# A layer of state-space mixing and routed experts on one core: the filling, the first turn and the end of the pipeline rearranged

## The chip, the cores and the metric

The kernel runs on one core of a Trainium2 chip. The metric is the device time of one execution in microseconds, as the median of several runs. The engines are TensorE (PE in the profile), VectorE (DVE), ScalarE (ACT), GpSimd (POOL) and SyncE (SP, which issues most DMAs).

## The reference

The input is 32 images of 16 x 16 positions with 64 channels, 256 tokens an image. Two steps with residual sums follow one another:

```
u   = layernorm(x)                              # over 64 channels
V, B, C, dt = split(u @ W_in)                   # 128, 16, 16, 8 columns; dt = softplus(dt + bias)
KV  = einsum(B, V * dt * A)                     # over the 256 tokens of an image; 8 heads, 16 x 16
y   = C @ KV + D * V
x   = x + (layernorm(y) * gamma + beta) @ W_out
t   = layernorm(x)
w   = softmax of the two largest of t @ Wg + bg # the other 6 of 8 experts have weight 0
x   = x + sum over 8 experts of w_e * (gelu(t @ W1_e + b1_e) @ W2_e + b2_e)   # hidden size 256
```

## The kernel before

Four images (8 tiles of 128 tokens) are a group; there are 8 groups. All engines are programmed by hand: each has a list of instructions in a fixed order, and semaphores are waited for in that order. A function of each engine does one step for one group.

A group g passes through these steps. **In**: statistics, centring and scaling of x (VectorE `stats_in`, `centre_in`, `scale_in`; GpSimd `scales_in` for the inverse root, `add_bw` for a constant added to x), a split into two 16-bit halves side by side, transposes on TensorE (`transposes`, L669), copied by ScalarE (`copy_ut`). **V**: `vbd_of` (L706) in three parts, copied by `copy_vbd`; `step_inputs`, `softplus`, `steps` make dt, and `scale_v` (L1107) multiplies V with it. **K**: `kv_of` (L732) sums B times V over the tokens. For groups 0 to 2 (`FULL_K = 3`, L213) it does so in fp32, 16 matmul passes; from group 3 on in three products of 16-bit parts, 24 matmuls, for which VectorE makes `split_b` (b_hi, b_lo) and v_lo (L1118); the high half of V is read in place. `kg_of` and `rg_of` turn K into one matrix an image, to which `add_constant` adds the D part, split again by `low_rg`. **Y**: `y_of` (L782) for each image; ScalarE `squares` sums the squares and copies the output columns; `inner_variance`, GpSimd `inner_scales`, and the mix into x1 (`finish_mix`; for group 0 `finish_first_mix` on VectorE). **Router**: `ffn_stats`, `ffn_centre`, `scales`, `ffn_scale`, `ffn_split` on VectorE and GpSimd, `flip` (L799) on TensorE, `flip_out`, `logits_of`, `top_two`, `tanh_of`, `gate_weights`, `flip_gates`, `copy_wdt`; SP stores the gates to DRAM and loads them back, spread over the partitions, 16 loads a group. **Experts**: `first_products` (L811) of two units an expert in 16-bit parts, `gelu` on ScalarE, `second_product` (L828) in fp32, `weigh` on VectorE, the sums of experts on GpSimd (the last two of the last group on VectorE), `flip_sum`, `add_x`, and a store.

The order is that of a software pipeline. `fill()` of each engine brings group 0 up to its experts, group 1 to y and group 2 to V. Then `turn(g)` runs the 8 experts of group g, and places between them, by the expert's number p, router and mix of g+1, K and y of g+2, V of g+3 and the input of g+4. In the first turn there are no second products of a group before. At present the filling also holds the transposes and the copy of group 3 (`transposes(3)`, `copy_ut(3)`) and `tanh_of(0)` ahead of the first GELU, and on VectorE `add_constant(1)` ahead of `ffn_scale(0)`. PSUM has 8 banks of 512 columns; `shared` are banks 6 and 7, which most steps use in turn, so that many waits are for a bank to be read.

At the end, the last three second products, VectorE's `weigh`, the sums of experts 6 and 7, four transposes, `add_x` and one store of the group stand one behind the other.

## Time and profile before

| | |
|---|---|
| Runs | 319.7 us median of 3 (318.37 to 321.48) |
| Profiled execution | 320.04 us, span 318.2 us from first to last instruction |
| TensorE | busy 288.0 us, 91% of the span |
| VectorE, ScalarE, GpSimd | 227.5, 213.6, 153.2 us |
| Mean granted clock of TensorE | 0.971 of the full clock |

A timeline row gives start, duration, engine, line of the kernel, operation, operands, and in brackets how long the engine had idled before it and for whom. The chain of waits is the chain of work that ended last, followed back from the last instruction; its rows give start, duration and what ran. Busy shares are averages over stretches with different limits, so the stretches are read one by one.

### The profile page before, as it was taken

The page shows a single profiled execution, that of the slowest core. Times are in us where ns is not written, and L with a number is a line of the kernel's source. Part 1 is how long each engine was busy: PE and PEld are TensorE (multiplying, and loading weights), DVE is VectorE, ACT ScalarE, POOL GpSimd, SP SyncE. Part 2 cuts the span into 40 slices and gives each one's busy share as a digit, 9 for nine tenths or more (in the row PEclk, how much of TensorE's full clock was granted, in tenths as well). Part 3 has the DMA queues.
Part 4 walks back from the last instruction along what each step waited for, and adds up shares of the span by engine and source line. Part 5 has one row for each costly group of instructions (what it writes and reads, how often), then busy time and mean ns, then how long its engine had stood idle before and what let it go on. Part 6 is the DMA issues. An engine that isn't in the chain of part 4 may idle for free.

```text
span 318.2 us, 6243 instructions
## 1 busy us (share of the span) xinstructions
PE 288.0 (91%) x2092; PEld 126.0 (40%) x2092; DVE 227.5 (72%) x714; ACT 213.6 (67%) x418; POOL 153.2 (48%) x125
## 2 busy tenths in 40 slices
PE   0588749999999999999999999999999999899992
PEld 0577735533343334333443344342434223232330
DVE  4786688399959896998789896887767475921324
ACT  1345249797769777987778787976667666567550
POOL 5240700746783199607980598237802680432070
PEclk9999678799999999999999999999999999999999
DMA  3980000191271017201460136211810062128011
GB/s 83 211 187 2 1 0 3 33 210 27 62 175 36 2 54 173 79 0 40 106 153 9 35 104 134 33 34 45 195 32 27 26 175 79 34 65 195 11 33 33
DMA packets 48047, 23.35 MB, mean 73 GB/s; under 512 B 6912, under 2 KB 47504, under 8 KB 48016
## 3 DMA queue, kind: packets, MB, share of 16 engines
q1 hardware_dynamic: 47136, 22.92, 29.9%
q8 instruction: 16, 0.26, 0.3%
q10 hardware_dynamic: 880, 0.05, 0.2%
q14 instruction: 15, 0.12, 0.1%
HBM read 20.59 MB, written 2.36 MB: 72 GB/s over the span
## 4 chain that ended last, share of the span: by engine, by line
PE 73%; ACT 11%; DVE 8%; issue 5%; DMA 1%; POOL 1%; DVEq 0%; ACTq 0%; POOLq 0%
PE bank L837 31%; PE bank L823 23%; ACT h L594 4%; PE bank L728 4%; PE bank L794 3%; PE bank L749 3%; PE bank L762 2%; ACT L524 2%; ACT sq L560 2%; PE bank L808 1%; PE bank L778 1%; DVE hw L1221 1%; DVE wd L1224 1%; ACT L528 1%; PE bank L754 1%
## 5 line engine op out<-in xcount | busy, mean ns | idle before, releaser
L594 ACT ACTIVATE h<-bank,b_c 128x1024 f32<-128x1024 f32 x128 | 136.2, 1113 | 42.5 <-PE bank L823 41.9
L837 PE MATMUL bank<-h,w_s 128*64 128x512 f32 x512 | 123.5, 604 | 0.0
L1234 DVE SCALAR_TENSOR_TENSOR wy<-bank,b_c,gb 128x512 f32<-128x512 f32 x64 | 47.6, 747 | 45.3 <-PE bank L837 45.2
L823 PE MATMUL bank<-xt,w_hi 64*128 64x512 f16 x512 | 77.6, 382 | 1.4 <-ACT h L594 1.0
L277 POOL TENSOR_TENSOR acc<-acc,wy 128x512 f32<-128x512 f32 x46 | 65.8, 1430 | 14.3 <-DVE wy L1234 11.8
L837 PEld LDWEIGHTS bank<-h,w_s 128*64 128x64 f32 x512 | 31.2, 136 | 52.9 <-issue 50.8
L277 POOL TENSOR_TENSOR acc<-wy 128x512 f32<-128x512 f32 x8 | 10.1, 1268 | 86.8 <-PE bank L873 82.1
L823 PE MATMUL bank<-xt,w_lo 64*128 64x512 f16 x256 | 48.8, 378 | 0.0
L823 PEld LDWEIGHTS bank<-xt,w_hi 64*128 64x128 f16 x512 | 19.4, 95 | 45.0 <-ACT h L594 19.8
L961 DVE BATCH_NORM_STATS2 st<-x 128x6 f32<-128x64 f32 x128 | 17.7, 211 | 19.5 <-POOL x L411 15.6
L400 POOL TENSOR_TENSOR rstd_y<-veps_y,neg_half 128x8 f32<-128x8 f32 x8 | 13.2, 1644 | 29.1 <-DVE veps_y L1178 28.7
L823 PEld LDWEIGHTS bank<-xt,w_lo 64*128 64x128 f16 x256 | 12.6, 95 | 15.4 <-issue 0.6
L387 POOL TENSOR_TENSOR x<-x,bw 128x512 f32<-128x512 f32 x8 | 14.5, 1814 | 8.3 <-ACT bw L479 8.3
L374 POOL TENSOR_TENSOR rstd<-veps,neg_half 128x8 f32<-128x8 f32 x8 | 14.4, 1798 | 6.8 <-DVE veps L975 5.8
L560 ACT ACTIVATE sq<-bank 128x128 f32<-128x128 f32 x64 | 17.1, 280 | 0.6 <-PE bank L794 0.3
L395 POOL TENSOR_TENSOR rstd<-veps,neg_half 128x8 f32<-128x8 f32 x8 | 13.6, 1697 | 6.8 <-DVE veps L975 6.8
L508 ACT ACTIVATE v<-bank 128x384 f32<-128x384 f32 (+1 forms) x24 | 11.0, 460 | 8.1 <-PE bank L728 7.8
L498 ACT COPY ut<-bank 128x1024 f16<-128x1024 f16 x8 | 8.1, 1017 | 12.0 <-PE bank L681 12.0
L794 PE MATMUL bank<-rg,ut 128*128 128x192 bf16 x64 | 15.3, 279 | 0.3 <-DVE rg_lo L1158 0.3
L681 PE MATMUL bank<-ident,us 128*128 128x128 f16 x64 | 6.2, 255 | 10.1 <-DVE us L1064 10.1
L794 PE MATMUL bank<-rg_lo,ut 128*128 128x192 f16 x64 | 15.0, 273 | 0.0
L728 PE MATMUL bank<-vbd_hi,ut 128*128 128x152 f16 x64 | 13.3, 272 | 1.2 <-ACT ut L498 1.1
(129 smaller groups left out, 424.5 us busy)
## 6 DMA issues: line engine op xcount, KB each, us to landing
gb<-gates_dram SPq DMA_DIRECT2D x128, 128.0 KB, 4.8
out_dram<-out_s SPq DMA_DIRECT2D x8, 256.0 KB, 2.3
w<-in_L_ffn_W_dram SPq DMA_DIRECT2D x2, 512.0 KB, 6.2
x<-in_x_dram SPq DMA_DIRECT2D x2, 256.0 KB, 3.3
x<-in_x_dram SPq DMA_DIRECT2D x1, 512.0 KB, 4.0
w_s<-in_L_ffn_W_dram SPq DMA_DIRECT2D x1, 512.0 KB, 7.2
gates_dram<-wdt SPq DMA_DIRECT2D x8, 32.0 KB, 1.8
w_vbd<-in_L_conv_W_in_dram SPq DMA_DIRECT2D x2, 36.0 KB, 2.9
```

Source lines behind the costliest of these rows:

```text
L277: eng.tensor_tensor(acc[:, :], first[:, :], wy[e % WBUFS][:, :], ALU.add).then_inc(S["acc_added"], 1)
L374: pool.tensor_tensor(rstd[:, :], veps[:, :], neg_half[:, :], ALU.pow).then_inc(S["rstd_ready"], 1)
L387: pool.tensor_tensor(xg, xg, bw[:, :].unsqueeze(1).to_broadcast([P, TILES, C]), ALU.add).then_inc(S["xbw_ready"], 1)
L395: pool.tensor_tensor(rstd2[:, :], veps2[:, :], neg_half[:, :], ALU.pow).then_inc(S["rstd2_ready"], 1)
L560: ins = act.activation(sq[:, j, :], yo_p(g, b)[:, j * RG:j * RG + D_INNER], ACT.Square, accum_out=ssq[:, t:t + 1])
L594: act.activation(h32[c % BUFS][:, :], z_p[c % 2][:, :], ACT.Gelu, bias=b1_c[:, c:c + 1], scale=1.0 / WSCALE).then_inc(S["h_ready"], 1)
L728: ins = pe.matmul(vbd_p(g, part)[:, t - t0, :], ut[g % 3][:, t * P:(t + 1) * P], w[:, :], start=(t == t0 and w is vbd_hi), stop=True, skip ...
L794: ins = pe.matmul(yo_p(g, b)[:, j * RG:(j + 1) * RG], ut[g % 3][:, t * P:(t + 1) * P], w[:, b * RG:(b + 1) * RG], start=(j == 0 and w is r ...
L823: ins = pe.matmul(z_p[c % 2][:, k * HALF:(k + 1) * HALF], w[rows, c * P:(c + 1) * P], xt[g % 2][rows, part * HALF:(part + 1) * HALF], star ...
L837: ins = pe.matmul(y_p[e % 2][k * C:(k + 1) * C, :], w2_s[:, c, :], h32[c % BUFS][:, k * HALF:(k + 1) * HALF], start=(c == HALVES * e), sto ...
L961: ins = dve.bn_stats(s[:, t, :], src[:, t * C:(t + 1) * C])
L1234: dve.scalar_tensor_tensor(out=wy[e % WBUFS][:, :], in0=y_p[e % 2], scalar=b2_c[:, e:e + 1], in1=gb[e][:, :], op0=ALU.add, op1=ALU.mult).t ...
```

## The change

K of group 0 is made of 16-bit parts as from group 3 on (FULL_K becomes the pair of groups 1 and 2), with `split_b(0)` and v_lo(0) on VectorE in the filling. In the filling `ffn_split(0)` and `flip(0)` (into bank 3) go ahead of group 1's `add_constant` and `rg_of`; V of group 2 goes ahead of `kg_of(1)`; the input scaling of group 2, the statistics of group 3, and GpSimd's add_bw(0) and scales_in(3) go later. The transposes of group 3, their copy and `tanh_of(0)` go into the first turn, where V of group 3 already is; the turn gets an order of its own on TensorE, ScalarE and VectorE. The transposes of group 4 use bank 6. At the end, the last second product, its weighing, its sum, the transposes, the residual sum and the store go in two halves of 256 columns.

```diff
-        FILL_V, FILL_Y, FULL_K = 3, 2, 3
+        FILL_V, FILL_Y, FULL_K = 3, 2, (1, 2)
+        last_y = [y_p[(EXPERTS - 1) % 2], z_p[0]]
+        last_sum = [shared[1], shared[0]]
+        CHUNK = HALF // 2
+        def splits(g):
+            return 1 if g == 0 else g + 1 - len(FULL_K)
...
@@ SP
-            store(GROUPS - 1)
-            sp.wait_ge(S["out_done"], 16 * GROUPS)
+            for part in range(2):
+                sp.wait_ge(S["out_ready"], GROUPS + part)
+                sp.dma_start(out_v[GROUPS - 1][:, part::2], by_image(flat(out_s))[:, part::2]
+                             ).then_inc(S["out_done"], 16)
+            sp.wait_ge(S["out_done"], 16 * (GROUPS + 1))
@@ GpSimd, fill
                 scales_in(1)
+                scales_in(2)
                 add_bw(0)
-                scales_in(2)
                 inner_scales(0)
-                scales_in(3)
                 pool.wait_ge(S["x1_ready"], 1)
                 add_bw(1)
                 scales(0)
+                scales_in(3)
@@ ScalarE, fill
                 copy_kvt(1)
-                copy_vbd(2, 0)
+                for part in range(3):
+                    copy_vbd(2, part)
                 copy_kg(1)
-                copy_vbd(2, 1)
-                copy_vbd(2, 2)
                 high_w1(1)
+                softplus(2)
                 flip_out(0)
-                softplus(2)
                 gelu_tables()
                 for b in range(IMAGES):
                     squares(1, b)
-                copy_ut(3)
-                tanh_of(0)
+            def first_turn():
+                for p in range(EXPERTS):
+                    if p == 3:
+                        copy_vbd(3, 1)
+                    if p == 4:
+                        copy_vbd(3, 2)
+                    if p == 6:
+                        squares(2, 1)
+                    if p == 7:
+                        squares(2, 3)
+                    gelu(0, HALVES * p)
+                    if p == 5:
+                        squares(2, 0)
+                        flip_out(1)
+                    if p == 7:
+                        tanh_of(1)
+                    gelu(0, HALVES * p + 1)
+                    if p == 0:
+                        copy_ut(3)
+                        tanh_of(0)
+                    if p == 1:
+                        copy_vbd(3, 0)
+                        copy_wdt(0)
+                    if p == 2:
+                        copy_kvt(2)
+                    if p == 3:
+                        copy_kg(2)
+                    if p == 4:
+                        softplus_tables()
+                        softplus(3)
+                        gelu_tables()
+                    if p == 6:
+                        squares(2, 2)
             def turn(g):
+                if g == 1:
+                    copy_wdt(1)
...
@@ TensorE, fill
                 kv_of(1)
-                vbd_of(2, 0)
+                for part in range(3):
+                    vbd_of(2, part)
                 kg_of(1)
-                vbd_of(2, 1)
-                vbd_of(2, 2)
+                flip(0)
                 rg_of(1)
-                flip(0)
                 pe.wait_ge(w_split, 1)
                 logits_of(0)
                 for b in range(IMAGES):
                     y_of(1, b)
-                transposes(3)
+            def first_turn():
+                for p in range(EXPERTS):
+                    first_products(0, p, True)
+                    if p == 0:
+                        transposes(3)
+                    if p == 1:
+                        vbd_of(3, 0)
+                        flip_gates(0)
+                    if p == 2:
+                        kv_of(2)
+                    if p == 3:
+                        kg_of(2)
+                    if p == 4:
+                        pe.wait_ge(S["vbd_sbuf"], 3 * FILL_V + 3)
+                        rg_of(2)
+                    if p == 5:
+                        y_of(2, 0)
+                        flip(1)
+                    if p == 6:
+                        y_of(2, 2)
+                        logits_of(1)
+                    if p >= BEHIND:
+                        second_product(0, p - BEHIND)
+                    if p == 2:
+                        vbd_of(3, 1)
+                    if p == 3:
+                        vbd_of(3, 2)
+                    if p == 5:
+                        y_of(2, 1)
+                    if p == 6:
+                        y_of(2, 3)
+                    if p == 7:
+                        transposes(4)
+                        flip_gates(1)
@@ TensorE, end
+            def last_second_product():
+                g, e = GROUPS - 1, EXPERTS - 1
+                pe.wait_ge(S["h_ready"], UNITS * GROUPS)
+                pe.wait_ge(S["wy_ready"], EXPERTS * g + e - 1)
+                for part in range(2):
+                    for c in range(HALVES * e, HALVES * (e + 1)):
+                        for k in range(2):
+                            ins = pe.matmul(last_y[part][k * C:(k + 1) * C, 0:CHUNK], w2_s[:, c, :],
+                                            h32[c % BUFS][:, k * HALF + part * CHUNK:k * HALF + (part + 1) * CHUNK],
+                                            start=(c == HALVES * e), stop=(c == HALVES * e + 1),
+                                            skip_group_check=True)
+                    ins.then_inc(S["mm2_done"], 1)
+            def last_flip_sum():
+                for part in range(2):
+                    pe.wait_ge(S["acc_added"], added(GROUPS - 1, EXPERTS - 1) + part)
+                    if part == 0:
+                        pe.wait_ge(S["out_ready"], GROUPS - 1)
+                    for q in range(2):
+                        ins = pe.transpose(last_sum[part][:, q * P:(q + 1) * P],
+                                           acc[:, part * CHUNK + q * P:part * CHUNK + (q + 1) * P], ident[:, :])
+                    ins.then_inc(S["flipped"], 1)
...
@@ VectorE, fill
                 step_inputs(0)
+                split_b(0)
                 finish_weights()
                 steps(0)
                 scale_v(0)
                 stats_in(2)
                 centre_in(2)
                 low_w1(0)
-                scale_in(2)
                 add_constant(0)
                 low_rg(0)
+                scale_in(2)
                 low_half(2)
                 step_inputs(1)
-                stats_in(3)
                 inner_variance(0)
                 steps(1)
                 scale_v(1)
                 finish_first_mix()
                 ffn_stats(0)
                 ffn_centre(0)
-                add_constant(1)
-                centre_in(3)
+                split_router_weights()
                 ffn_scale(0)
                 ffn_split(0)
+                step_inputs(2)
+                stats_in(3)
+                add_constant(1)
                 low_rg(1)
-                step_inputs(2)
-                split_router_weights()
+                centre_in(3)
                 scale_in(3)
                 low_half(3)
                 top_two(0)
                 steps(2)
                 gate_weights(0)
                 scale_v(2)
                 low_w1(1)
+            def first_turn():
+                dve.wait_ge(b2_loaded, 32)
+                inner_variance(1)
+                for p in range(2, EXPERTS):
+                    if p >= 3:
+                        weigh(0, p - 3)
+                    if p == 2:
+                        ffn_stats(1)
+                        ffn_centre(1)
+                    if p == 3:
+                        ffn_scale(1)
+                        ffn_split(1)
+                    if p == 4:
+                        step_inputs(3)
+                        add_constant(2)
+                        low_rg(2)
+                    if p == 5:
+                        split_b(3)
+                        stats_in(4)
+                        steps(3)
+                    if p == 6:
+                        centre_in(4)
+                        scale_in(4)
+                        top_two(1)
+                    if p == 7:
+                        gate_weights(1)
+                        scale_v(3)
@@ VectorE, end
+            def weigh_last(part):
+                g, e = GROUPS - 1, EXPERTS - 1
+                cols = slice(part * CHUNK, (part + 1) * CHUNK)
+                dve.wait_ge(S["mm2_done"], EXPERTS * GROUPS + part)
+                dve.wait_ge(gb_loaded[e], 32 * GROUPS)
+                dve.wait_ge(S["acc_added"], added(g, e - WBUFS))
+                dve.scalar_tensor_tensor(out=wy[e % WBUFS][:, cols], in0=last_y[part][:, 0:CHUNK], scalar=b2_c[:, e:e + 1],
+                                         in1=gb[e][:, cols], op0=ALU.add, op1=ALU.mult).then_inc(S["wy_ready"], 1)
+            def add_last(part):
+                g, e = GROUPS - 1, EXPERTS - 1
+                cols = slice(part * CHUNK, (part + 1) * CHUNK)
+                dve.wait_ge(S["wy_ready"], EXPERTS * GROUPS + part)
+                dve.wait_ge(S["acc_added"], added(g, e - 1) + part)
+                dve.tensor_tensor(acc[:, cols], acc[:, cols], wy[e % WBUFS][:, cols],
+                                  ALU.add).then_inc(S["acc_added"], 1)
+            def add_last_x(part):
+                g = GROUPS - 1
+                dve.wait_ge(S["flipped"], GROUPS + part)
+                if part == 0:
+                    dve.wait_ge(S["out_done"], 16 * g)
+                by_half = "p (k q c) -> p q k c"
+                qs = slice(2 * part, 2 * part + 2)
+                dve.tensor_tensor(flat(out_s).rearrange(by_half, k=2, c=C)[:, qs],
+                                  last_sum[part][:, 0:CHUNK].rearrange("p (q k c) -> p q k c", k=2, c=C),
+                                  group_of(x1, g, TILES * C).rearrange(by_half, k=2, c=C)[:, qs],
+                                  ALU.add).then_inc(S["out_ready"], 1)
...
-                    for e in range(EXPERTS - BEHIND - 1, EXPERTS):
+                    for e in range(EXPERTS - BEHIND - 1, EXPERTS - 1):
                         weigh(g, e)
-                    for e in range(EXPERTS - LATE, EXPERTS):
-                        add_expert(dve, g, e)
-                    add_x(g)
+                    add_expert(dve, g, EXPERTS - 2)
+                    for part in range(2):
+                        weigh_last(part)
+                        add_last(part)
+                    for part in range(2):
+                        add_last_x(part)
```

## Rows read from the trace of the kernel before

**Rows 1.** Stretches: us from:to, length, busy us (count) by engine, granted clock, DMA.

```profile
46.00:50.60 4.60, 3.90 (x40) 3.57 (x40) 4.28 (x33) 4.54 (x20) 0.00 (x0) 0.50 0.00 0
...
58.00:60.00 2.00, 2.00 (x12) 1.04 (x13) 0.17 (x2) 0.80 (x3) 1.72 (x2) 0.50 0.07 16
...
84.59:118.44 33.85, 33.60 (x267) 13.58 (x265) 28.25 (x87) 26.89 (x52) 19.89 (x15) 1.00 0.29 72
```

**Rows 2.** ScalarE's timeline, end of the filling and first GELUs.

```profile
48.31 0.28 ACT L560 ACTIVATE sq<-bank 128x128 f32<-128x128 f32 x1
...
51.12 1.03 ACT L498 COPY ut<-bank 128x1024 f16<-128x1024 f16 x1
...
52.13 2.14 ACT L594 ACTIVATE h<-bank,b_c 128x1024 f32<-128x1024 f32 x2
```

**Rows 3.** Chain of waits in the first turn: start, us, what.

```profile
69.88 0.51 PE bank L794 x4
...
74.58 1.87 PE bank L837 x8
76.45 1.40 PE bank L823 x12
...
84.66 1.40 PE bank L823 x12
```

**Rows 4.** Chain of waits: K, rg and flip in the filling; K of group 3.

```profile
18.75 3.35 PE bank L749 x16
...
39.82 1.16 PE bank L778 x8
...
44.47 1.05 PE bank L808 x8
...
90.33 0.69 PE bank L754 x24
```

**Rows 5.** VectorE's timeline in the filling.

```profile
15.92 0.22 DVE L1042 TENSOR_TENSOR jw<-gw,bank 128x64 f32<-128x64 f32 x1 [0.30 <-PE bank L692]
...
17.00 1.22 DVE L1111 TENSOR_TENSOR v<-v,da 128x1024 f32<-128x1024 f32 x1
...
25.57 0.96 DVE L1150 TENSOR_TENSOR rg<-bank,rg_const 128x768 f32<-128x768 f32 x1 [1.28 <-PE bank L778]
...
41.07 0.96 DVE L1150 TENSOR_TENSOR rg<-bank,rg_const 128x768 f32<-128x768 f32 x1 [3.78 <-PE bank L778]
...
42.54 0.68 DVE L990 TENSOR_TENSOR xf<-xc,rstd 128x512 f32<-128x512 f32 x1
```

**Rows 6.** VectorE's timeline in the first turn.

```profile
55.45 0.17 DVE L1178 TENSOR_SCALAR veps_y<-ssq 128x8 f32<-128x8 f32 x1
...
59.83 1.12 DVE L961 BATCH_NORM_STATS2 st<-x 128x6 f32<-128x64 f32 x8 [4.21 <-POOL x L411]
...
63.48 1.68 DVE L990 TENSOR_TENSOR xf<-xc,rstd 128x512 f32<-128x512 f32 x1 [0.73 <-POOL rstd L395]
...
68.86 0.96 DVE L1158 TENSOR_TENSOR rg_lo<-rg 128x768 f16<-128x768 f32 x1
```

**Rows 7.** Groups of instructions: v_lo, busy us, mean ns, idle before.

```profile
L1118 DVE TENSOR_TENSOR v_lo<-v 128x1024 f16<-128x1024 f32 x5 | 10.9, 2177 | 0.2
```

**Rows 8.** GpSimd's timeline: scales of group 0, add_bw in the first turn.

```profile
36.77 2.03 POOL L395 TENSOR_TENSOR rstd<-veps,neg_half 128x8 f32<-128x8 f32 x1 [0.62 <-DVE veps L975]
...
63.35 2.94 POOL L387 TENSOR_TENSOR x<-x,bw 128x512 f32<-128x512 f32 x2
```

**Rows 9.** Timeline of all engines at the end.

```profile
306.47 5.37 PE L837 MATMUL bank<-h,w_s 128*64 128x512 f32 x24
...
312.55 1.48 DVE L277 TENSOR_TENSOR acc<-acc,wy 128x512 f32<-128x512 f32 x2
...
314.78 0.69 DVE L1243 TENSOR_TENSOR out_s<-bank,x 128x512 f32<-128x512 f32 x1 [0.75 <-PE bank L873]
```

**Rows 10.** DMA issues: KB each, us from issue to landing.

```profile
out_dram<-out_s SPq DMA_DIRECT2D x8, 256.0 KB, 2.3
```

More of the change, by code:

```diff
@@ L502, in copy_vbd @@
                 act.wait_ge(S["vbd_psum"], 3 * g + part + 1)
-                if part == 0 and g - 2 >= FULL_K:
-                    act.wait_ge(S["b_split"], g - 1 - FULL_K)
+                if part == 0 and g > FILL_V + 1:
+                    act.wait_ge(S["b_split"], splits(g - 2))
                 if part == 0 and g > 1:
@@ L653, in turn @@
                     gelu(g, HALVES * p + 1)
-                    if p == 1 and g == 0:
-                        copy_wdt(0)
                     if p == 0 and has(c):
@@ L719, in vbd_of @@
                 if part == 1 and g == FILL_V:
-                    pe.wait_ge(S["ut_sbuf"], 4)
-                if part == 2 and g == FILL_V:
                     pe.wait_ge(S["wdt_sbuf"], 1)
+                if part == 1 and g == FILL_V + 1:
+                    pe.wait_ge(S["wdt_sbuf"], 2)
                 if part == 2 and g >= FILL_V:
@@ L945, in turn @@
                 if g == GROUPS - 1:
-                    for e in range(EXPERTS - BEHIND, EXPERTS):
+                    for e in range(EXPERTS - BEHIND, EXPERTS - 1):
                         second_product(g, e)
-                    flip_sum(g)
+                    last_second_product()
+                    last_flip_sum()
             fill()
```

53 lines of the change are left out of this document (31 added, 22 removed).

## The prediction

> **What bounds the kernel now.** I read four views in this order. The stretches say which engine is full: in a steady turn TensorE is busy 33.60 of 33.85 us at the full clock [rows 1], so no time comes out of turns 1 to 7 unless TensorE work goes away, and the change takes none there. The chain of waits and the engines' timelines then show the three places where TensorE is not the limit: the filling, most of the first turn, and the end. The first GELU starts at 52.13 [rows 2] and turn 1's first products at 84.66 [rows 3]; what the change gains ahead of the end is how much earlier that second instant comes. A profile of this kernel is 320.04 us with a span of 318.2; the median of three runs is 319.7, 0.3 less, and I take the gain off the median.
>
> **K of group 0 in 16-bit parts.** Removed: 16 fp32 matmul passes, 3.35 us [rows 4], which end at 22.10. Added: 24 16-bit ones, which took 0.69 us for a later group [rows 4]; the clock of the filling is in part half of the full one [rows 1], so the ends are 0.69 and 1.38, and I take 0.9. On VectorE come split_b (two small instructions) and v_lo. split_b lies in front of a 0.30 us wait for TensorE [rows 5]; it is free at best, and no dearer than the 0.96 us of low_rg [rows 6], which is six times as wide, so 0.7 net of that wait at worst; I take 0.1. v_lo takes 2.18 us in every turn [rows 7], but low_rg, the same kind of subtraction over 768 columns, takes 0.96, hence 1.28 for 1024. I take 1.28, because GpSimd's next instructions wait for statistics that VectorE makes only after v_lo (its add_bw(0) now stands behind scales_in(2)). v(0) ends at 18.22 [rows 5]; plus 0.1, 1.3 and 0.9, K ends at 20.5 instead of 22.1: **1.6 earlier**. All the dear ends together give 0.4 later, the cheap ones 1.9 earlier. The Trainium skill's page "SBUF — State Buffer", section "Who interferes with whom", says that a VectorE operation with two SBUF inputs and a GpSimd operation reading SBUF exclude each other for a whole instruction. By that rule v_lo alone is the 1.28 and the 2.18 is waiting; read from the row alone, the shift would be 0.7 and the total 0.9 worse.
>
> **Its split and its flip ahead.** These 1.6 us pass down group 0's path (rg_sum, which waited 1.28 us for TensorE [rows 5], y, squares, mix, statistics) to scales(0), which ended at 38.80 [rows 8] and will end at 37.2. Moving stats_in(3) and scales_in(3) back keeps VectorE and GpSimd free for it. At present ffn_scale(0) stands behind add_constant(1), which sat idle for 3.78 us until 41.07 [rows 5]; now it starts as soon as the scales are there, and its 1.9 us with the split (42.54 to 44.47 [rows 4, 5]) end at 39.1 instead of 44.47. flip(0) follows at once, 1.05 us, then rg_of(1), 1.16 [rows 4], which was ready earlier and now queues behind the flip: add_constant(1) starts at 41.45, 0.4 later than at present; it and low_rg(1) take 0.96 each [rows 5, 6], so y_of(1) starts at 43.4. Its first image takes 0.9 at half clock (0.51 at full [rows 3]), the four squares 2.8 (48.31 to 51.12 [rows 2]), so squares end at 47.1. transposes(3) and copy_ut(3) no longer stand ahead of the first GELU, nor does tanh_of(0). The first products, from 46.0, need 1.4 at half clock for one unit; **the first GELU starts at 47.4, 4.7 earlier**.
>
> **The first turn, in its own order.** What left the filling is paid here. Two GELUs (2.14) and copy_ut(3) (1.03) [rows 2] now run ahead of tanh_of(0), which ends at 50.7 against about 52.1 at present. Behind it on VectorE, in order, are gate_weights(0), scale_v(2), low_w1(1) and inner_variance(1): 3.3 us to veps_y at 55.45 [rows 6], so at 53.9 now. The lead has shrunk to 1.5. The next 14.4 us to the end of low_rg(2) at 69.82 [rows 6] run through GpSimd's mix (VectorE idles 4.21), its scales, and ffn_scale and ffn_split, stretched by two add_bw of 2.94 us [rows 8]; none of it is shortened. The new order puts weigh(0,0) into the wait for the scales, and step_inputs(3) and weigh(0,1) ahead of add_constant(2): 0.5 net. low_rg(2) ends at 68.8 and y_of(2,0) starts there, 1.0 earlier than 69.88. Softplus(3) waits for that step_inputs too, and GELUs 10 and 11 behind it on ScalarE, by 1.1 us; what TensorE does meanwhile covers it.
>
> TensorE should reach y_of(2,0) at 66.8 if its clock is full. K2 starts at 53.5, when copy_vbd(3,0) behind GELU 3 lets it; then come three experts' first products (4.2) and three second products (5.6) [rows 3], and an estimated 3.5 for K2 itself, the rest of V3, kg and rg. So it waits 2.0 us, and 2.0 us of its slowness are covered. Behind y_of(2,0) the present kernel needs 14.78 us to turn 1 (69.88 to 84.66). Of these, one expert's first products (1.40) and one second product (1.87) [rows 3] are already done; flip(1), which stood ahead, comes after (0.5, half of flip(0)'s half-clock 1.05), and two images per expert wait for ScalarE's squares (0.2). That is 12.2: turn 1 starts at **81.0 instead of 84.66, 3.6 earlier**. The added waits: flip_gates(1) stands last, all of turn 1 queued behind it on TensorE, copy_wdt(1) first on ScalarE, the gate store and loads on SP; by the sum wd(1) is ready near 79.5, so it costs nothing, and if late it costs what it is late. copy_wdt(0) comes about 3.5 us earlier, so gates(0) are loaded by weigh(0,0). kv_of(2) stays fp32.
>
> **The end in two chunks.** The last three second products run 306.47 to 311.84 [rows 9]. The last is cut into halves of 256 columns in the same total time, the first half done about 0.9 early. At present VectorE weighs expert 7 and then makes both sums (to 314.03), then four transposes, add_x to 315.47, and the store [rows 9]. Now the sum of expert 6 and the first half's weigh and sum fit before or beside the second half: acc is done at 313.3, two transposes instead of four stand behind it, and the second half of add_x ends at 314.2, **1.25 earlier**. Two stores need two issues; the second follows the first by more than its issue time, and I give it the 2.3 us landing of the whole store [rows 10]. Ends: 0.3, if each half instruction costs nearly a whole one, and 1.9.
>
> **Sum.** 3.6 + 1.25 = 4.85: 319.7 − 4.85 = **314.9** (315.2 for a profile like the one shown).
>
> **Rivals.**
> 1. *TensorE, not VectorE's chain, sets the first turn* (the chain to low_rg(2) comes 2 us earlier, say by shorter add_bw collisions). Then the wait at y_of(2,0) vanishes: 314.9 − 2.0 = 312.9. For it: VectorE idles 4.21 on that chain. Against: nothing on GpSimd is shortened. Chance 0.13.
> 2. *The lead is lost in the collisions of VectorE and GpSimd.* ffn_scale took 1.68 and 0.68 [rows 5, 6] for one size. Two more such stretches of 1.3 (half of the 2.94) on v_lo(0), steps(3) or wd(1), all now on the path: 314.9 + 2.6 = 317.5. The variant that the 16-bit K saves nothing (shift 0 instead of 1.6) gives 316.5, and belongs here too. Chance 0.21.
> 3. *Slower: the clock.* TensorE is at half its clock, 1.2 GHz, from 46 to 50.6 and again from 58 to 60 [rows 1]. The first turn now starts earlier, on a filling with fewer matmuls, and its second and third experts wait for ScalarE. A microsecond of full-clock work at half clock costs one more. Covered are 2.0, and the gain is 4.85, so it decides from 6.9 us of such work on; should all 13.3 us between 53.5 and 66.8 run so, the time is 314.9 + 11.3 = 326. Against: from 53.5 on TensorE would have no gap ahead of y_of(2,0), and of today's like stretch the 2 us at 58 cost 1. Chance 0.08. The Trainium skill ("TensorE: Matmul & The Clock Gate", section "What's actually happening") holds that the throttled state is the default and that activity releases it, which the fall at 58 agrees with; by that rule gaps on TensorE speak against this change.
>
> The forecast has the rest, 0.58, and its own range is 313.3 to 316.5 (the K's ends, the end's 0.3 to 1.9).
>
> **Numbers.** About 1% (3.2 us) is what this kernel's runs can tell from no change, so faster means under 316.5. The forecast gives 0.54 of its 0.58 to that, rival 1 all, rival 2 little: 0.68. Slower has rival 3's 0.08. The same has 0.24. The range reaches from rival 1 with the cheap ends of K and of the stores, 312.0, to rival 2 with 1.3 us more at half clock, 318.8; a chance of about 0.2 lies outside.
>
> **What would show it.** K0's chain piece under 1.4 us and starting near 19.6; flip(0) near 39; first GELU near 47.4; veps_y(1) near 54; y_of(2,0) near 68.8, released by low_rg(2); turn 1 near 81; turns 1 to 7 unchanged at 33.8 and less; 1.2 us less from the last GELU to the end. I am wrong if v_lo(0) takes 2.2, if the clock row is at half after 54, or if TensorE waits for wd(1) ahead of turn 1.

## The result and the profile of the changed kernel

The changed kernel takes 318.01 us (median of 20 runs, 317.61 to 320.39); the kernel before took 319.76 us in the same series (20 runs, 318.37 to 321.48). The ratio is 0.995, with a 95% interval of 0.9933 to 0.9968: 1.75 us are gained where 4.85 were forecast. The profiled execution is longer than the median, 320.23 us with a span of 318.4. Two things in its trace go with that, and both are told below: TensorE's clock fell in its first turn, and its last store landed 1.6 us later than in most other executions with this end.

The early part went as forecast. The three rows are from the timelines of VectorE, TensorE and ScalarE (start, length, engine, line, operation, tiles, and in brackets the idle time before and what ended it):

```profile
18.24 1.23 DVE L1230 TENSOR_TENSOR v_lo<-v 128x1024 f16<-128x1024 f32 x1
...
39.04 1.03 PE L860 MATMUL bank<-ident,xs 128*128 128x128 f16 x8 [0.96 <-DVE xs L1253]
...
47.76 2.12 ACT L607 ACTIVATE h<-bank,b_c 128x1024 f32<-128x1024 f32 x2 [0.19 <-PE bank L875]
50.66 0.23 ACT L592 ACTIVATE half_tanh<-gap 128x8 f32<-128x8 f32 x1
```

v_lo(0) takes 1.23 us, flip(0) stands at 39.04, and the first GELU at 47.76 instead of 52.13 [rows 2]: 4.4 us of lead. Yet turn 1's first products start at 84.79, where the row of the stretch before starts at 84.59 [rows 1]. All of the lead is lost inside the first turn. From there on nothing differs: turn 1 has the same 33.60 us of TensorE work as before [rows 1], and from its start to the last second products it is 221.90 us (221.88 before).

```profile
66.30:70.80 4.50, 1.46 (x14) 0.48 (x12) 4.43 (x8) 2.25 (x5) 1.26 (x1) 1.00 0.71 183
70.80:75.20 4.40, 4.38 (x20) 1.79 (x20) 3.04 (x18) 3.61 (x8) 1.51 (x1) 0.61 0.03 7
...
84.79:118.65 33.86, 33.60 (x265) 13.58 (x265) 27.36 (x88) 27.04 (x53) 17.11 (x13) 1.00 0.31 75
```

These stretches have the columns of [rows 1]. In the first, TensorE is busy 1.46 of 4.50 us while VectorE is busy 4.43: VectorE is the limit. In the second the granted clock is 0.61, that is, mostly half of the full one. TensorE's timeline says what it waited for:

```profile
70.82 0.26 PE L844 MATMUL bank<-rg,ut 128*128 128x192 bf16 x1 [3.07 <-DVE rg_lo L1270]
...
72.04 3.24 PE L889 MATMUL bank<-h,w_s 128*64 128x512 f32 x8
...
84.56 0.30 PE L915 MATMUL bank<-ident,wd 128*64 128x128 f32 x1 [0.49 <-DVE wd L1336]
84.79 0.61 PE L875 MATMUL bank<-xt,w_hi 64*128 64x512 f16 x4
```

It stood 3.07 us for low_rg(2), made the next second product in 3.24 us instead of 1.94, and waited again, 0.49 us, for wd(1), the gates of group 1 that `gate_weights(1)` makes for `flip_gates(1)`. Both waits are for VectorE, whose timeline over the same time is the page to read:

```profile
54.45 0.17 DVE L1290 TENSOR_SCALAR veps_y<-ssq 128x8 f32<-128x8 f32 x1
...
62.89 1.69 DVE L1102 TENSOR_TENSOR xf<-xc,rstd 128x512 f32<-128x512 f32 x1
64.61 1.38 DVE L1251 CAST xs<-xf 128x512 f16<-128x512 f32 x1
66.03 0.69 DVE L1253 TENSOR_TENSOR xs<-xf,xs 128x512 f16<-128x512 f32 x1
...
67.55 1.26 DVE L1194 SCALAR_TENSOR_TENSOR zneg<-zdt 128x64 f32<-128x64 f32 x1
...
69.81 0.96 DVE L1270 TENSOR_TENSOR rg_lo<-rg 128x768 f16<-128x768 f32 x1
...
76.00 1.12 DVE L1095 SCALAR_TENSOR_TENSOR xc<-msum,x 128x512 f32<-128x512 f32 x1
77.21 1.59 DVE L1102 TENSOR_TENSOR u<-xc,rstd 128x512 f32<-128x512 f32 x1
...
82.94 1.17 DVE L1333 TENSOR_TENSOR hw<-hot,gate 128x64 f32<-128x64 f32 x1
...
84.28 0.22 DVE L1336 TENSOR_TENSOR wd<-hw 128x64 f32<-128x64 f32 x1
```

and beside it GpSimd's:

```profile
62.76 2.95 POOL L400 TENSOR_TENSOR x<-x,bw 128x512 f32<-128x512 f32 x2
67.46 1.26 POOL L287 TENSOR_TENSOR acc<-wy 128x512 f32<-128x512 f32 x1 [1.75 <-DVE wy L1346]
...
75.31 2.96 POOL L287 TENSOR_TENSOR acc<-acc,wy 128x512 f32<-128x512 f32 x2
...
82.77 1.27 POOL L287 TENSOR_TENSOR acc<-acc,wy 128x512 f32<-128x512 f32 x1 [1.04 <-DVE wy L1346]
```

Laid side by side, each stretched VectorE instruction has a GpSimd instruction beside it. zneg, over 64 columns, takes 1.26 us. It starts 0.09 us after GpSimd's first sum (67.46, 1.26 long) and ends 0.09 after it. hw at 82.94 (1.17; 0.23 for group 0) is beside the sum at 82.77, xf and the cast of xs (1.69 and 1.38) beside the two add_bw. The rule of the Trainium skill's page "SBUF — State Buffer", section "Who interferes with whom", is that VectorE and GpSimd share one port pair, which an instruction that needs it holds from start to end while the other engine's waits. The rows of zneg and hw bear this out.

Not all of these collisions are new. VectorE's timeline of the kernel before:

```profile
61.82 0.22 DVE L1082 SCALAR_TENSOR_TENSOR zneg<-zdt 128x64 f32<-128x64 f32 x1
...
65.19 1.37 DVE L1139 CAST xs<-xf 128x512 f16<-128x512 f32 x1
...
78.29 1.18 DVE L1221 TENSOR_TENSOR hw<-hot,gate 128x64 f32<-128x64 f32 x1
...
79.79 0.69 DVE L983 SCALAR_TENSOR_TENSOR xc<-msum,x 128x512 f32<-128x512 f32 x1
```

xf (1.68 [rows 6]), the cast and hw were as long then; zneg's collision is the change's own.

The end, from the timelines of TensorE, VectorE and SP's queue:

```profile
310.18 1.90 PE L936 MATMUL bank<-h,w_s 128*64 128x256 f32 x16
...
313.94 0.99 SPq L361 DMA_DIRECT2D out_dram<-out_s  x2
314.11 0.42 DVE L1387 TENSOR_TENSOR out_s<-bank,x 128x256 f32<-128x256 f32 x1 [0.20 <-PE bank L949]
```

The last second product, in halves, still takes 1.90 us, and add_x ends at 314.53. Before, it ended at 315.47 [rows 9], with the last second products starting 0.22 us earlier (306.47 against 306.69), so add_x comes 1.16 us earlier in the sequence. SP then waited 3.1 us for the stores here, 1.5 in eleven of the other thirteen executions profiled with this end, and 1.9 for the single store before.

### The profile page after: what moved, and what is told of

Same layout as the page of the kernel before. It is cut to its first block, busy times and chain, and to the rows that moved or that the text cites. A ratio compares the mean times of both kernels' runs of the same rounds, so it can differ in the third digit from the quotient of the medians.

```text
span 318.4 us, 6283 instructions
## 1 busy us (share of the span) xinstructions
PE 285.8 (90%) x2108; PEld 123.1 (39%) x2108; DVE 227.6 (71%) x720; ACT 213.9 (67%) x418; POOL 151.8 (48%) x125
## 4 chain that ended last, share of the span: by engine, by line
PE 57%; DVE 7%; ACT 7%; issue 4%; ACTq 0%; DVEq 0%
PE bank L889 27%; PE bank L875 20%; ACT h L607 4%; PE bank L844 2%; ACT L537 2%; PE bank L778 2%; DVE hw L1333 2%; DVE wd L1336 1%; PE bank L804 1%; PE bank L860 1%; PE bank L904 1%; PE bank L812 1%; ACT L541 1%; PE bank L925 1%; DVE out_s L1355 1%
## 5 line engine op out<-in xcount | busy, mean ns | idle before, releaser
L1346 DVE SCALAR_TENSOR_TENSOR wy<-bank,b_c,gb 128x512 f32<-128x512 f32 x63 | 46.8, 747 | 47.2 <-PE bank L889 46.4
L287 POOL TENSOR_TENSOR acc<-acc,wy 128x512 f32<-128x512 f32 x46 | 65.1, 1414 | 14.5 <-DVE wy L1346 11.8
L287 POOL TENSOR_TENSOR acc<-wy 128x512 f32<-128x512 f32 x8 | 10.1, 1268 | 84.1 <-PE bank L925 82.3
L521 ACT ACTIVATE v<-bank 128x384 f32<-128x384 f32 (+1 forms) x24 | 11.0, 457 | 10.7 <-PE bank L778 10.2
L731 PE MATMUL bank<-ident,us 128*128 128x128 f16 x64 | 5.8, 242 | 10.1 <-DVE us L1176 10.1
L844 PE MATMUL bank<-rg_lo,ut 128*128 128x192 f16 x64 | 14.3, 264 | 0.0
L400 POOL TENSOR_TENSOR x<-x,bw 128x512 f32<-128x512 f32 x8 | 13.5, 1693 | 1.7 <-DVE x L1283 1.7
```

The lines of the kernel that those rows point to most:

```text
L287: eng.tensor_tensor(acc[:, :], first[:, :], wy[e % WBUFS][:, :], ALU.add).then_inc(S["acc_added"], 1)
L400: pool.tensor_tensor(xg, xg, bw[:, :].unsqueeze(1).to_broadcast([P, TILES, C]), ALU.add).then_inc(S["xbw_ready"], 1)
L844: ins = pe.matmul(yo_p(g, b)[:, j * RG:(j + 1) * RG], ut[g % 3][:, t * P:(t + 1) * P], w[:, b * RG:(b + 1) * RG], start=(j == 0 and w is r ...
L1346: dve.scalar_tensor_tensor(out=wy[e % WBUFS][:, :], in0=y_p[e % 2], scalar=b2_c[:, e:e + 1], in1=gb[e][:, :], op0=ALU.add, op1=ALU.mult).t ...
```

## The experiments

All times are medians beside runs of the kernel before on the same chip, which gave 319.85 to 319.96 us. The table is for reading across: times in us; the columns behind the ratio are from the profiled execution of each kernel. veps_y(1) is the start of `inner_variance(1)`, the next two are the ends of low_rg(2) and of wd(1), "waits" are TensorE's for these two, and the last column, the start of the last three experts' second products, tells how much of the lead reached the end of the pipeline. The profiled executions of the changed kernel, e2, e9 and e13 were 2.2, 1.4, 1.1 and 0.8 us above their medians, so their last column is to be read with care. That of e3, at 321.73 us, lies 2.8 above its next one; the time of e3 is the median of the other nine (317.82 with it).

| kernel | time | ratio (95%) | veps_y(1) | low_rg(2) ends | wd(1) ends | waits | last products |
|---|---|---|---|---|---|---|---|
| before | 319.76 | 1 | 55.45 | 69.82 | 79.88 | 0.3, 0 | 306.47 |
| changed | 318.01 | 0.9933–0.9968 | 54.45 | 70.77 | 84.50 | 3.1, 0.5 | 306.69 |
| e1_old_end | 319.80 | 0.9973–1.0016 | 54.32 | 70.63 | 83.64 | 3.1, 1.4 | 305.84 |
| e2_k0_fp32 | 319.62 | 0.9973–1.0015 | 55.86 | 72.17 | 85.92 | 2.9, 0.5 | 308.11 |
| e3_rg_first | 317.18 | 0.9908–0.9963 | 54.23 | 68.86 | 83.18 | 1.4, 2.7 | 308.22 |
| e4_bw_fill | 315.73 | 0.9847–0.9909 | 54.10 | 68.49 | 81.51 | 1.1, 1.4 | 303.69 |
| e5_defer | 316.65 | 0.9871–0.9919 | 53.64 | 69.96 | 83.70 | 3.1, 0 | 305.20 |
| e6_rg_defer | 315.85 | 0.9851–0.9894 | 54.59 | 69.21 | 83.54 | 1.4, 1.3 | 304.21 |
| e7_bw_rg_defer | 313.94 | 0.9793–0.9844 | 54.17 | 66.86 | 81.20 | 0, 0 | 301.87 |
| e8_bw_rg_tanh_defer | 314.24 | 0.9801–0.9846 | 54.70 | 67.39 | 81.71 | 0, 0 | 302.44 |
| e9_before_k0_end | 318.18 | 0.9912–0.9956 | 54.38 | 68.76 | 79.67 | 0.3, 0 | 307.10 |
| e10_tanh_early | 315.81 | 0.9856–0.9908 | 52.09 | 68.68 | 81.70 | 1.6, 1.4 | 303.86 |
| e11_bw_rg_defer2 | 313.63 | 0.9791–0.9840 | 53.97 | 66.66 | 81.00 | 0, 0 | 301.51 |
| e12_sp3_first | 317.66 | 0.9920–0.9975 | 54.03 | 70.35 | 83.38 | 1.2, 0.9 | 305.54 |
| e13_rg_tanh_defer | 314.40 | 0.9795–0.9853 | 52.60 | 67.22 | 81.53 | 0, 0 | 302.00 |
| e14_gate_best | 313.48 | 0.9768–0.9821 | 52.59 | 67.10 | 81.43 | 0, 0 | 301.74 |

### The parts of the change

**e1_old_end: the old end back.**

```diff
-                    for e in range(EXPERTS - BEHIND, EXPERTS - 1):
-                        second_product(g, e)
-                    last_second_product()
-                    last_flip_sum()
+                    for e in range(EXPERTS - BEHIND, EXPERTS):
+                        second_product(g, e)
+                    flip_sum(g)
```

(and likewise on VectorE and SP).

> The changed kernel (318.0 us, 0.995 of the kernel before) with the end as it was: one second product of 512 columns, one weigh, one add_x, one store. Theory of the prediction: the chunks are worth 1.25 us, so this takes 319.2 and stands at 0.999 of the kernel before. Rival: VectorE is 1.2 us earlier, but in the profile after, the two stores end as late as the one did, so the end gains nothing: 318.0, 0.995.

It is back at 319.80 us, level with before: the new end is worth 1.8 us by the medians. From the start of the last products to the end of the span it is 11.73 us before, 11.76 here, and 10.1 in e4 (313.8 less 303.69): 1.63, that is 1.16 on VectorE and some 0.4 by the shorter wait for the last store. Without the new end, then, the filling and the first turn together gained nothing that can be measured.

**e2_k0_fp32: K of group 0 in fp32 again.**

```diff
-        FILL_V, FILL_Y, FULL_K = 3, 2, (1, 2)
+        FILL_V, FILL_Y, FULL_K = 3, 2, (0, 1, 2)
```

(without split_b(0)).

> The changed kernel with K of group 0 in fp32 again and no split_b(0); all else as changed. If the shift of 1.7 us of the first GELU passes whole through VectorE's chain to turn 1, this takes 319.7, 1.000 of the kernel before. If the first turn is set by something that the filling does not move, or if the lead is swallowed by waits, it stays at 318.0, 0.995. In the profile veps_y(1) should be at 56.1 instead of 54.45.

319.62 us, 1.6 slower than the changed kernel, and veps_y(1), low_rg(2) and wd(1) all come 1.4 later. In the new orders the shift of K passes down whole.

**e9_before_k0_end: the kernel before with these two parts only,** its orders of the filling and the first turn kept (the edits of e1 and e2, the other way round).

> The kernel before with only two parts of the change: K of group 0 in 16-bit parts, and the end in two chunks. The orders of the filling and of the first turn are those of before. The runs e1 and e2 put each of the two at 1.5 to 1.8 us. Theory (both pass here too, and the new orders of the filling and the first turn together lose what is missing to the 1.75 us of the whole change): 316.3 to 317.0, faster than the changed kernel. Rival (the earlier K is only worth something because of the new orders; here the wait for the statistics of groups 1 to 3 hides it): 318.0 to 318.5.

318.18 us, as fast as the whole change, so the rival is nearer: of its 1.78 us the end explains 1.63. The seven executions run from 317.15 to 319.24, three of them near 317.2, so how much of K is lost here is not known to better than about 1 us. In the profiled one the shift of K is there (low_rg(2) ends 1.06 earlier than before), and TensorE takes it back:

```profile
67.91 0.61 PE L818 MATMUL bank<-ident,xs 128*128 128x128 f16 x8 [1.74 <-DVE rg L1184]
...
69.25 3.59 PE L847 MATMUL bank<-h,w_s 128*64 128x512 f32 x8
```

TensorE now reaches flip(1) ahead of VectorE, waits 1.74 us, and then makes a second product in 3.59 us, most of it at half its clock (granted clock 0.50 from 70 to 72). Against the kernel before less the end's 1.63 (318.3 us), the new orders without the earlier K (e2) are 1.3 us slower, and with it they are level with e9. So the new orders make K's shift count, and by these medians lose about as much of their own.

### What holds VectorE's chain

**e3_rg_first: step_inputs(3), add_constant(2) and low_rg(2) ahead of weigh(0,1).**

```diff
                 for p in range(2, EXPERTS):
+                    if p == 4:
+                        step_inputs(3)
+                        add_constant(2)
+                        low_rg(2)
                     if p >= 3:
                         weigh(0, p - 3)
```

(and not behind it).

> The changed kernel with step_inputs(3), add_constant(2) and low_rg(2) ahead of weigh(0,1) on VectorE in the first turn. Theory A (VectorE's chain to low_rg(2) sets the first turn, and weigh(0,1) wakes a sum on GpSimd that holds up the zneg of step_inputs by 1.1 us): low_rg(2) ends 1.7 earlier, TensorE waits 1.3 instead of 3.1 ahead of y_of(2,0), turn 1 starts 1.7 earlier and up to 1.6 more if the clock then does not fall; 316.3, 0.989, or less. Rival B (the transposes and the copy of group 3 on TensorE and ScalarE, paid in the first turn, set it): no change, 318.0.

weigh(0,1) no longer wakes GpSimd's first sum ahead of zneg, which takes 0.22 us again, and low_rg(2) ends at 68.86, 1.9 earlier. The time falls by less. Of the nine executions besides the profiled one, five took 316.78 to 317.18 us and four 318.45 to 318.98, that is 1 us less than the changed kernel or nearly 1 more: theory A had 316.3 or less, rival B 318.0. TensorE's waits in the profiled execution (engine, line, released by: us in all, times, longest):

```profile
PE bank L915 <- DVE wd L1336: 2.7, 1, 2.7
PE bank L844 <- DVE rg_lo L1270: 1.4, 1, 1.4
```

The wait moved: 2.7 us for wd(1) instead of 0.5. In this execution the clock fell after it (granted clock 0.50 from 84.0 to 88.4). The five faster executions have a mean granted clock of 0.977 to 0.981, the four slower ones 0.964 to 0.972, so a fall of the clock may be what parts the two groups; that is not shown.

**e4_bw_fill: add_bw(2) and add_bw(3) of GpSimd at the end of the filling instead of in the first turn.**

```diff
                 scales_in(3)
+                add_bw(2)
+                add_bw(3)
...
-                    if p in (3, 4) and g == 0:
-                        add_bw(p - 1)
```

> The changed kernel with add_bw(2) and add_bw(3) on GpSimd at the end of the filling, where it idles from 42.9 on, instead of in the first turn, where they run beside ffn_scale(1) and ffn_split(1). Theory A: these two take 1.85 us instead of 3.8, low_rg(2) ends 1.9 earlier, turn 1 starts 1.9 earlier and more if the clock does not fall: 316.1, 0.989, or less. Rival B: no change, 318.0. The filling could lose up to 1.3 if add_bw blocks low_rg(1).

315.73 us, 2.3 less. The stretched pair on VectorE is gone, zneg's collision with the first sum is still there:

```profile
62.55 0.69 DVE L1102 TENSOR_TENSOR xf<-xc,rstd 128x512 f32<-128x512 f32 x1
63.28 0.43 DVE L1251 CAST xs<-xf 128x512 f16<-128x512 f32 x1
...
65.26 1.26 DVE L1194 SCALAR_TENSOR_TENSOR zneg<-zdt 128x64 f32<-128x64 f32 x1
```

**e10_tanh_early: tanh_of(0) between the first two GELUs.**

```diff
                     gelu(0, HALVES * p)
+                    if p == 0:
+                        tanh_of(0)
                     gelu(0, HALVES * p + 1)
                     if p == 0:
                         copy_ut(3)
-                        tanh_of(0)
```

> Only tanh_of(0) is moved: on ScalarE it stands between the first two GELUs instead of behind the second one and copy_ut(3), some 2 us earlier. If VectorE's chain from the tanh on sets the whole first turn (gate_weights(0), the mix, low_rg(2), wd(1)): 1.2 to 2 us faster, 316.0 to 316.8. Rival (the chain is set further down, by GpSimd or by the loads of the gates, or by TensorE): 317.5 to 318.0.

315.81 us, 2.2 less, from moving one instruction of 0.2 us:

```profile
47.32 1.11 ACT L607 ACTIVATE h<-bank,b_c 128x1024 f32<-128x1024 f32 x1 [0.39 <-PE bank L876]
48.34 0.20 ACT L592 ACTIVATE half_tanh<-gap 128x8 f32<-128x8 f32 x1
...
68.74 0.26 PE L845 MATMUL bank<-rg,ut 128*128 128x192 bf16 x1 [1.60 <-DVE rg_lo L1271]
...
81.75 0.30 PE L916 MATMUL bank<-ident,wd 128*64 128x128 f32 x1 [1.40 <-DVE wd L1337]
```

tanh_of(0) at 48.34 instead of 50.66 brings veps_y(1) 2.4, low_rg(2) 2.1 and wd(1) 2.8 us earlier. The chain from the tanh to wd(1) is the path through the changed kernel's first turn, and the change put two GELUs and a copy ahead of its head.

### What the end of the first turn waits for

**e5_defer: flip_gates(1) and copy_wdt(1) into turn 1.**

```diff
                     if p == 7:
                         transposes(4)
-                        flip_gates(1)
...
                     first_products(g, p, False)
+                    if p == 0 and g == 1:
+                        flip_gates(1)
```

(copy_wdt(1) behind turn 1's first GELU).

> flip_gates(1) and copy_wdt(1) move out of the end of the first turn into turn 1 (behind its first pair of matmul groups); all else as in the changed kernel. Theory (the wait for wd(1) at the end of the first turn sets when turn 1 starts, and an idle TensorE there can lose its full clock): the 0.5 to 1.4 us that TensorE waited for wd(1) go, and 0.5 to 1.5 us from the time: 316.5 to 317.5. Rival (something else sets turn 1, the 2.0 to 3.1 us ahead of y_of(2,0) are what counts): 318.0, no change.

316.65 us, 1.4 less. The wait for wd(1) is gone, although wd(1) ends as long after veps_y(1) as in the changed kernel (30.06 us for 30.05).

**e6_rg_defer: e3 and e5 together.**

> As the run before, and in addition low_rg(2) with its inputs stands ahead of weigh(0,1) on VectorE, as in the run e3_rg_first, where TensorE waited 2.7 us for wd(1). Theory: now both gains pass: 1.9 us from y_of(2,0) and the wait for wd(1), 315.0 to 316.3. Rival (the time that the earlier low_rg(2) wins is lost elsewhere, not at wd(1)): 317.0 to 318.0, as e3_rg_first.

315.85 us: 1.3 below e3 and 0.8 below e5. Both gains pass in part; of the wait for wd(1), 1.3 us are still there, as wd(1) at 83.54 is late even for its new place.

**e7_bw_rg_defer: e4 added.**

> As the run before, and in addition the two add_bw of GpSimd stand at the end of the filling, as in e4_bw_fill (315.7). Theory (collisions with GpSimd and the wait for wd(1) are separate losses): 1.5 to 2.5 us below e4_bw_fill, 313.2 to 314.3. Rival (both take away the same loss): 315.2 to 315.8.

313.94 us, as the theory had it. No wait for low_rg(2) or wd(1) is left after 62 us; what there is, is ScalarE's:

```profile
PE bank L875 <- ACT h L607: 0.6, 1, 0.6
```

**e11_bw_rg_defer2: flip_gates(1) one step further back,** behind vbd_of(4,0).

> e7_bw_rg_defer, with flip_gates(1) one step further back in turn 1, behind vbd_of(4,0), since TensorE still waited 1.2 us for wd(1) there. Theory (that wait is on the path): 0.5 to 1.2 us below e7, 312.8 to 313.4. Rival (ScalarE's GELUs set the start of turn 1 by now): 313.9, as e7.

313.63 us, 0.3 less and between the two expectations. The expectation rests on a misreading of mine: the 1.2 us at the line of flip_gates in e7 was flip_gates(0)'s wait for wd(0) at 52.04, since a line of a helper adds up its calls. With no wait for wd(1) left in e7 there was little to gain.

**e12_sp3_first: second_product(0,3) ahead of y_of(2,0),** into TensorE's hole.

```diff
                     if p >= BEHIND:
                         second_product(0, p - BEHIND)
+                    if p == 5:
+                        y_of(2, 0)
+                        flip(1)
```

(and not ahead of it).

> The changed kernel with second_product(0,3) ahead of y_of(2,0) and flip(1) on TensorE instead of behind them, so that 1.9 us of work stand in the 3.1 us in which TensorE waits for low_rg(2). If TensorE's work behind y_of(2,0) sets turn 1: 1.5 to 1.9 us faster, 316.2. If wd(1) at the end of VectorE's chain sets it: what is won turns into a longer wait for wd(1), up to 0.5 us faster at most, or slower by what weigh(0,3) now takes ahead of VectorE's chain; 317.5 to 318.3.

317.66 us, 0.35 less: work put into the hole is not won, since wd(1) ends at 83.38 all the same. TensorE then waits 0.8 us for ScalarE's copy of y and runs at half its clock for a while (granted clock 0.53 from 72 to 74), and still has 0.9 to wait for wd(1).

### Are the three losses one?

**e8_bw_rg_tanh_defer: e7 with the early tanh.**

> As the run before, and in addition tanh_of(0) stands on ScalarE between the first two GELUs, ahead of copy_ut(3) and the second GELU, so that gate_weights(0), low_w1(1) and inner_variance(1) come about 1.5 to 2 us earlier. If the head of VectorE's chain (the tanh) sets the time: 1 to 2 us below e7_bw_rg_defer. Rival: with both waits gone TensorE's own work bounds the first turn, or the gate loads bound weigh(0,0), and the time is that of e7 within 0.5 us.

314.24 us, no gain over e7. It does not settle the matter, since the tanh could not come early here:

```profile
49.42 0.21 ACT L592 ACTIVATE half_tanh<-gap 128x8 f32<-128x8 f32 x1 [0.53 <-DVE gap L1317]
```

gap(0) is at 49.21 instead of 47.22, as GpSimd's add_bw in the filling now run beside VectorE's work for group 3, which stands ahead of top_two(0). VectorE reaches the gates only at 51.19 (50.93 in the changed kernel), and veps_y(1) is at 54.70.

**e13_rg_tanh_defer: the early tanh, low_rg(2) ahead, flip_gates(1) as in e11, and nothing moved on GpSimd.**

> The changed kernel with three moves at once and no move on GpSimd: tanh_of(0) between the first two GELUs (e10), step_inputs(3), add_constant(2) and low_rg(2) ahead of weigh(0,1) (e3), and flip_gates(1) in turn 1 behind vbd_of(4,0) (e11). The two add_bw stay in the first turn. If the three losses are separate: e10's 315.8 less the 1.4 us that TensorE waited there for wd(1) and less up to 1.6 us that it waited for low_rg(2): 313.0 to 314.2. Rival (GpSimd's add_bw is what holds VectorE's chain, and without moving them the gains turn into a wait for wd(1) in turn 1): 314.8 to 315.8.

314.40 us (313.64 to 315.23), between the two. TensorE's waits for low_rg(2) and wd(1) are gone without touching GpSimd, so the rival's mechanism falls, but it buys no more than e7.

**e14_gate_best: add_bw(2) in the filling once gap(0) is there, add_bw(3) in turn 1.**

```diff
                 scales_in(3)
+                pool.wait_ge(S["gap_ready"], 1)
+                add_bw(2)
...
-                    if p in (3, 4) and g == 0:
-                        add_bw(p - 1)
+                    if p == 4 and g == 1:
+                        add_bw(3)
```

> As e13, and in addition the two add_bw leave the first turn in another way than in e4: add_bw(2) in the filling, but only once gap(0) is there, so that it doesn't hold up centre_in(3), scale_in(3) and top_two(0) as in e8, and add_bw(3) in turn 1. If collisions and the place of the tanh are separate losses: 1 to 2 us below e13 and e11, 311.8 to 312.8. Rival (with the waits for low_rg(2) and wd(1) gone TensorE's own work bounds the first turn, and earlier operands buy nothing): 313.2 to 313.8.

313.48 us, where the rival had it. Gone are the collisions with add_bw and that of zneg (hw still takes 1.17), but the step of e13 to low_rg(2) is not shorter (67.10 against 67.22), because weigh(0,0) now waits for the loads of the gates ahead of ffn_scale(1):

```profile
62.21 0.75 DVE L1350 SCALAR_TENSOR_TENSOR wy<-bank,b_c,gb 128x512 f32<-128x512 f32 x1 [2.78 <-DMA gb<-gates_dram]
62.87 0.68 DVE L1106 TENSOR_TENSOR xf<-xc,rstd 128x512 f32<-128x512 f32 x1
```

So the losses are not additive. e10 takes 2.2 us, e4 2.3, e5 1.4; e7, e8, e11, e13 and e14, each with most of them, end between 313.5 and 314.4, with TensorE waiting only 0.6 us for a GELU after 62 us. From there on TensorE's own work bounds the first turn; ahead of it e7 and e11 still wait 1.2 us for wd(0), e13 and e14 0.6 for GELUs. The best of them, e14 and e11, are 6.3 to 6.5 us faster than the kernel before and 4.4 to 4.5 faster than the changed one; 0.15 us between the two says nothing.

## Why the prediction missed

**K of group 0, right.** 1.6 us earlier was forecast; v_lo(0) took 1.23 (1.28 taken, 2.18 the dear end), ScalarE copied the result of K 1.76 us earlier than before (20.36 against 22.12), and e2 puts its worth at 1.6 in the new orders. In the old ones little of it is left (e9).

**The lead of the first GELU, right within 0.4.** flip(0) at 39.0 as forecast, the first GELU at 47.76 for 47.4.

**The first turn up to low_rg(2): the step that failed first.** Forecast 68.8, measured 70.77. Three terms make the 1.97. veps_y(1) came at 54.45 instead of 53.9; most of that is an idle 0.47 us between the gates (L1330) and hw (L1333), 0.1 before. From veps_y(1) to xf it is 8.44 us, 8.03 before; GpSimd's scales took 2.06 us instead of 1.65, as VectorE's xc now starts 0.14 us ahead of them (60.59 for 60.73) and no longer 0.34 behind (62.07 for 61.73). weigh(0,0) also waited 0.72 us for the gates, where none was forecast, but the scales ended later still (62.79). And from the second half of xs to rg_lo it is 3.78 us where it was 2.26, so 1.52 more and not the "0.5 net" that I put for the new order: step_inputs(3), which had stood in a free moment while VectorE waited for the scales, costs 1.53 on the path, 1.04 of it by zneg's collision with the sum that weigh(0,1) had just released. Instructions of 0.2 us were counted at their free price.

**"wd(1) is ready near 79.5, so it costs nothing": the step furthest off.** It was ready at 84.50, and in e1, with no fall of the clock, at 83.64. From the end of low_rg(2) the forecast had 10.7 us; before it was 10.06, in e1 13.0. The difference is in the diff: centre_in(4) and scale_in(4), which had stood behind wd(1) (xc at 79.79 before), now stand ahead of top_two(1). From the start of xc to the start of lg, which follows them, it is 76.00 to 79.18, 3.2 us, stretched by two sums of GpSimd. I listed what queues behind flip_gates(1), not what was moved ahead of wd(1) on VectorE. They are not the whole of it. logits_of(1), which top_two(1) reads first (as lg), now stands behind another expert's products on TensorE, too. The rows of e1:

```profile
76.01 0.17 PE L901 MATMUL bank<-wg_lo,xt 128*128 128x16 f16 x1
...
78.33 0.21 DVE L1302 SCALAR_TENSOR_TENSOR lg<-bank,bg_b 128x64 f32<-128x64 f32 x1
```

The logits end there at 76.18, 5.55 us behind low_rg(2) (2.92 before, where lg came at 74.72), so with the two out of the way lg could start at most 2.1 us earlier; in the changed kernel, where the logits end at 77.95, at most 1.2. That price is read from the timeline; no run puts centre_in(4) and scale_in(4) back. In e3's profile the later wd(1) takes back what low_rg(2) gained, and e5 shows that moving the waiter, not the work, gives the wait back.

**The 12.2 us from y_of(2,0) to turn 1, right as work, wrong as time.** In e1 it is 13.25 (70.69 to 83.94), of which 1.39 are the wait for wd(1): 11.86 of work. In the changed kernel's profile it is 13.97. TensorE reached y_of(2,0) at 67.75 and not 66.8, which the wait for low_rg(2) covered.

**The clock.** Rival 3 had its place wrong and its size too large. From 53.5 to 66.8 the clock stayed full; it fell only behind the 3.07 us hole, and there one second product and one flip cost 1.6 us more. VectorE waited 1.30 us for that second product ahead of a weigh. As TensorE waits 0.9 longer for wd(1) in e1, turn 1 started only 0.85 later than there.

**The end, right in its mechanism, 0.4 too small:** 1.25 forecast, 1.63 measured in the traces. VectorE gained 1.16; the rest is the last store, which I had at the same 2.3 us for half the size.

**The sum.** 3.6 + 1.25 was forecast. Measured are 0.65 (e1: 83.94 for 84.59) or −0.20 (the profile of the changed kernel) for the first turn, and 1.63 for the end. Against the forecast 81.0, turn 1 is 2.9 us late in e1: low_rg(2) makes 1.8 of it and the wait for wd(1) 1.4, and there was 0.3 less work. Rival 2, the lead lost in collisions, with 317.5, was nearest in kind and in size, though on other instructions than v_lo(0): e3 shows it on zneg, and the row of the scales reads the same way. The collisions that e4 takes away, on xf and xs, were in the kernel before too, so that gain is no part of the lead. Collisions were half of the story: the other half was order. Rival 1 is what e7 and e14 became: with VectorE's waits gone, 313.5 to 313.9, against its 312.9. In e7 TensorE reaches y_of(2,0) at 67.41 and turn 1 at 79.72, where the prediction's terms without the wait give 66.8 and 79.0.

Left open are where the idle 0.47 us between gates and hw comes from, and at which of the holes the clock falls. The idle 0.47 us stands in every profile with K of group 0 in 16-bit parts, e9 with the old orders included, and in neither with fp32 (before and e2).

## What to carry to other kernels

When a pipeline's filling is shortened, follow the lead down the chain that ends last, instruction by instruction, and ask of each moved instruction what it was free beside before: here step_inputs had stood in a wait and cost 1.5 us on the path, and centre_in and scale_in had stood behind the last consumer and held it up by up to 2.1 us once ahead of it. A tiny instruction at the head of a long chain (a tanh of 0.2 us) belongs ahead of the big ones. An operand that is late for its last place in a stage can be served by moving its consumer into the next stage, as in e5. After filling one wait, look for the next engine that is late before adding up gains.

## What the runs showed of the hardware

- A VectorE instruction over 64 columns, 0.22 us alone, takes 1.17 to 1.26 beside a GpSimd sum over 512 columns; the short ones lose the most in proportion, and a plain cast (0.43) is stretched too, to 1.38.
- The same hole of 3.07 us ahead of y_of(2,0) ended in the changed kernel with a fall of TensorE's clock to half (the stretch from 70.80 to 75.20, shown above) and in e1 without one, where the same stretch reads:

```profile
70.80:75.20 4.40, 4.40 (x36) 1.94 (x34) 4.17 (x20) 4.40 (x14) 1.64 (x2) 1.00 0.01 4
```

  TensorE starts 36 matmuls there instead of 20. The Trainium skill's page "TensorE: Matmul & The Clock Gate", section "What's actually happening", says that the point at which the clock changes differs from run to run of one kernel. The changed kernel and e1 differ only at the end, and they agree with it. In e5 the clock fell behind a wait of 3.1 us as well (0.69 over the same stretch), and in e9 behind one of 1.74; behind the 1.6 us in e10 it stayed at 1.00 (68 to 78). So here the length of a hole alone did not tell whether the clock falls.
- Two stores of 128 KB each, the second issued 0.6 us after the first, made SP wait 1.5 us at the end in most executions and 2.8 to 3.1 in three; one store of 256 KB made it wait 1.9.
